# A windowed-attention and expert layer on one core: TensorE's order in a pair changed, keys spread by DMA

## The chip, the cores and the metric

The kernel runs on one core of one Trainium2 chip. The metric is the device time of an execution in microseconds (us). The kernel before took 372.56 us as the median of three runs, which lay between 372.09 and 373.84 us.

## The reference, cut to what matters

The input is x with 8 batches of 512 tokens of 128 features, all in float32. A layer norm is followed by attention with 16 heads of 8 features. Each token sees itself and the 31 tokens before it. The result is projected and added to x. A second layer norm follows, and a feed-forward stage: one shared gated block for all tokens, and one of eight router choices for each token, of which seven are experts and the eighth is none.

```
qkv = x @ W_qkv + b_qkv
q, k, v = ...                                   # each [b, 16 heads, t, 8]
scores = einsum('bnid,bnjd->bnij', q, k) / sqrt(8)
mask = (diff < 0) | (diff >= 32)
attn = softmax(where(mask, -inf, scores))
out = einsum('bnij,bnjd->bnid', attn, v) ... @ W_out + b_out
x = x + out
x = x + 2 * top_value * expert(norm(x)) + shared(norm(x))
```

## The kernel before, in words

There are five instruction streams, each written out in order in its own function; semaphores connect them. Nothing plans the order at run time: what stands first in a stream goes first. SP issues transfers, GpSimd (POOL) normalises and adds residuals, ScalarE (ACT) empties PSUM and takes exponentials, VectorE (DVE) finds maxima, transposes and divides, and TensorE (PE) multiplies.

**Tiles.** A batch has four tiles of 128 tokens. The attention works on pairs of tiles: pair p belongs to batch b = p // 2, and h = p % 2 says whether it is the first or the second pair of the batch. There are 16 pairs (NP), numbered from 0. Every 32 queries of a tile see 64 keys.

**One pair.** `scores(p)` puts the mask into PSUM (L1224) and adds query times key (L1234, 64 small products of 32x32). `find_max` takes the maxima of each half of the heads (L863). `shift_scores(p, half)` subtracts them in PSUM (L1246), and ScalarE's exponential of that half follows (L668). VectorE transposes the result (L893, `turn_probs`). `weigh_values(p)` makes 128 small products with the values (L1265). VectorE divides by the sums and transposes (`output`, L898 to L915), `project(p)` multiplies by the output weights (L1275), ScalarE empties that (L674), POOL adds it to x (`residual`, L430), and VectorE takes the statistics for the second norm (`moments_after`, L920). The PSUM tensor of the scores is used by every pair, so `scores(p + 1)` waits until both exponentials of pair p are done.

**The loop is skewed.** While pair p has its maxima taken, TensorE works on the value products of pair p - 1, and it projects pair p - 1 before it starts the scores of pair p + 1. In the kernel before, the order in a pair is: scores, then transposes or queries of a later batch, value products, first shift, values or keys of a later batch, second shift, projection.

**The jobs for a later batch.** These are `turn_x(n)` (four transposes of the normalised x, L1194), `queries(n)` (L1199), `keys(n)` (L1205) and `values(n)` (L1211). ScalarE empties each of them (`evict_xnT` L637, `evict_q` L643, `evict_k` L650, `evict_v` L660). In the kernel before, the transposes, keys and queries run two batches ahead (`b + 2`), and the values one batch ahead.

**Keys.** The scores multiply 32 features, which are four heads, at a time, so the keys stand in Kx once for each of the four places of a head in its group, with zeros in the rows of the other three. `evict_k` writes this with four activations of 128x512, each with a scale of one or zero for every row (`head_of`).

**Values.** `spread_values(n, half)` moves V to VD, in which each block of 32 queries has its two blocks of keys. It is eight transfers on SP for a half, which is what one pair needs. Behind each half SP issues two more transfers: loads of the experts' down weights while there are any, and then pads of the buffer of sorted rows (`load_or_pad`, L294 and L302; 26 in all for 32 places).

**GpSimd.** In each of the first ten iterations of its loop it adds a residual, splits expert weights in two parts (L438, L444), and in every second one normalises a coming batch (L416), when the batch before has been transposed.

**Behind the attention** come the router, the shared block for all batches, the scatter of the tokens to their experts, and the steps over the experts' tiles.

Of the kernel before, what the change touches and what calls it, by code (L numbers as in the profile page):

```python
# [8 lines left out]
def windowed_attention_top1_moe_kernel(  # L9
# [19 lines left out]
    ACT = mybir.ActivationFunctionType  # L29
# [3 lines left out]
    P = 128  # L33
# [35 lines left out]
    with ctx:  # L69
# [3 lines left out]
        def sb(name, shape, dt=f32):  # L73
            place[name] = nc.sbuf_base
            return ctx.enter_context(nc.sbuf_tensor(name, shape, dt))

        def sb_over(old, name, shape, dt=f32):

            return nc.alloc_sbuf_tensor_at(name, shape, dt, offset=place[old])

        def sem(name):
            return ctx.enter_context(nc.semaphore(name))
# [88 lines left out]
        xn2T_lo = sb_over("Kx", "xn2T_lo", [P, NT * P], f32r)  # L171

        xs = sb("xs", [P, RING, ROW])
        base = sb_over("xn", "base", [P, RING, D])
        logitsT = sb_over("xnT", "logitsT", [P, T])
        first_lo = sb_over("xn", "first_lo", [P, T], f32r)
# [30 lines left out]
        q_done, k_done, v_done = sem("q_done"), sem("k_done"), sem("v_done")  # L207
        q_ready, k_ready, v_ready = sem("q_ready"), sem("k_ready"), sem("v_ready")
        v_in = [sem(f"v_in{h}") for h in range(2)]
        s_done, max_done, shifted = sem("s_done"), sem("max_done"), sem("shifted")  # L210
        exp_done, pt_done, pv_done = sem("exp_done"), sem("pt_done"), sem("pv_done")
        rden_done, on_done, ot_done = sem("rden_done"), sem("on_done"), sem("ot_done")
# [49 lines left out]
        def _(sp):  # L262
# [12 lines left out]
            def spread_values(n, half):  # L275
# [14 lines left out]
                    VD[0:BLK, first : 2 * half + 2, 0, 0, :, :], V[P - BLK :, n % 2, first - 1 : 2 * half + 1, :, :]  # L290
                ).then_inc(v_in[half], 16)

            def load_down(e):
                sp.dma_start(  # L294
                    down_sb[:, e, :].rearrange("p (c d) -> p c d", d=D), w_down[e, :, :].rearrange("(c p) d -> p c d", p=P)
                ).then_inc(experts_in[2], 16)
# [22 lines left out]
                    write_pads(piece)  # L319

            for n in range(B):
                for half in range(2):
                    spread_values(n, half)
                    load_or_pad()
                    load_or_pad()
# [22 lines left out]
        def _(pool):  # L348
# [173 lines left out]
            for p in range(EARLY):  # L522
                b, h = divmod(p, PPB)
                residual(p)
                split(p, False)
                if h == 1 and b + 3 < B:
                    normalise(b + 3)
                split(p, True)
                if h == 1 and b + 2 < B:
                    add_bias(b + 2)  # L530
# [81 lines left out]
        def _(act):  # L612
# [33 lines left out]

            def evict_k(n, odd):
                act.wait_ge(k_done, n + 1)
                for h in range(HPG):
                    last = nc.scalar.activation(  # L650
                        Kx[:, odd, h, BLK:], psB[:, :], ACT.Identity, bias=bk_of[:, h : h + 1], scale=head_of[:, h : h + 1]
                    )
                last.then_inc(k_ready, 1)
# [10 lines left out]
            def exponentials(p, half):  # L664
                act.wait_ge(shifted, p * HALVES + half + 1)
                if p > 0:
                    act.wait_ge(pt_done, (p - 1) * HALVES + half + 1)
                nc.scalar.activation(Pr[:, half, :], psS[:, half, :], ACT.Exp, scale=SCALE).then_inc(exp_done, 1)  # L668
# [33 lines left out]
                act.wait_ge(pv_done, NT)  # L702
                nc.scalar.copy(xn2T_hi[:, b * T : (b + 1) * T], xn2T[:, b * T : (b + 1) * T]).then_inc(xn2T_hi_ready, 1)

            def pair(p, edge=None):

                b, h = divmod(p, PPB)
                odd = b % 2
                exponentials(p, 0)
                exponentials(p, 1)  # L710
                if p > 0:
                    evict_proj(p - 1)
                if p == 0:
                    evict_xnT(1)
                    evict_q(1, 1, first=True)
                    evict_k(1, 1)
                elif p == 1:
                    evict_v(1, 1, first=True)
                    evict_xnT(2)
                    evict_k(2, 0)  # L720
                    evict_q(2, 0)
                elif h == 0 and b + 1 < B:
                    evict_v(b + 1, 1 - odd)
                    if b + 2 < B:
                        evict_xnT(b + 2)
                elif h == 1 and b + 2 < B:
                    evict_k(b + 2, odd)
                    evict_q(b + 2, odd)

            for p in range(NP - 3):  # L730
                pair(p)
# [76 lines left out]
        def _(dve):  # L808
# [123 lines left out]
            for p in range(NP):  # L932
                find_max(p, 0)
                find_max(p, 1)
                if p > 0:
                    output(p - 1)
                turn_probs(p, 0)
                turn_probs(p, 1)
                if p > 0:
                    moments_after(p - 1)  # L940
            output(NP - 1)

# [243 lines left out]
        def _(pe):  # L1186
# [27 lines left out]
            def scores(p):  # L1214
                b, h = divmod(p, PPB)
                if h == 0:
                    pe.wait_ge(q_ready, b + 1)
                    pe.wait_ge(k_ready, b + 1)
                if p > 0:
                    pe.wait_ge(exp_done, p * HALVES)  # L1220
                for j in range(NJ):
                    for g in range(NG):
                        r = slice(g * BLK, (g + 1) * BLK)
                        mm(  # L1224
                            psG[j * BLK : (j + 1) * BLK, g, :], pick_h[r, :],
                            mask_h[r, 0 if h == 0 and j == 0 else 1, :, :],
                            start=True, stop=False, skip_group_check=True,
                        )
                for t in range(TPP):
                    for j in range(NJ):  # L1230
                        at = (h * TPP + t) * P + j * BLK
                        for g in range(NG):
                            r = slice(g * BLK, (g + 1) * BLK)
                            last = mm(  # L1234
                                psG[j * BLK : (j + 1) * BLK, g, t * HPG * KEYS : (t + 1) * HPG * KEYS],
                                Qx[r, b % 2, at : at + BLK], Kx[r, b % 2, :, at : at + KEYS],
                                start=False, stop=True, skip_group_check=True,
                            )
                last.then_inc(s_done, 1)
# [9 lines left out]
                    )  # L1249
                last.then_inc(shifted, 1)  # L1250

            def weigh_values(p):

                b, half = divmod(p, PPB)
                pe.wait_ge(pt_done, (p + 1) * HALVES)
                if p > 0:
                    pe.wait_ge(on_done, p)
                    pe.wait_ge(proj_ready, p)
                pe.wait_ge(v_in[half], 16 * 2 * NJ * b + 16 * 2 * NJ)
                for t in range(TPP):  # L1260
                    for hh in range(HPG):
                        for c in range(2):
                            for g in range(NG):
                                at = (((g % GPH) * TPP + t) * HPG + hh) * KEYS + c * BLK
                                last = mm(  # L1265
                                    psO[g * BLK : (g + 1) * BLK, t, hh * NJ * VW : (hh + 1) * NJ * VW],
                                    PT[:, g // GPH, at : at + BLK], VD[:, half * TPP + t, c, :, g * HPG + hh, :],
                                    start=(c == 0), stop=(c == 1),
                                )
                    last.then_inc(pv_done, 1)  # L1270

            def project(p):
                pe.wait_ge(ot_done, p + 1)
# [127 lines left out]
            shift_scores(0, 1)  # L1401
            turn_x(1)
            scores(1)
            queries(1)
            keys(1)
            weigh_values(0)
            shift_scores(1, 0)
            values(1)
            shift_scores(1, 1)
            project(0)  # L1410
            turn_x(2)
            scores(2)
            keys(2)
            queries(2)
            weigh_values(1)
            for p in range(2, NP):
                b, h = divmod(p, PPB)
                shift_scores(p, 0)
                if h == 0 and b + 1 < B:
                    values(b + 1)  # L1420
                if h == 1 and b + 2 < B:
                    keys(b + 2)
                if p >= NP - 2:
                    turn_rows(2 * (p - NP + 2) + 1)
                shift_scores(p, 1)
                project(p - 1)
                if p + 1 < NP:
                    scores(p + 1)
                if h == 0 and b + 2 < B:
                    turn_x(b + 2)  # L1430
                if h == 1 and b + 2 < B:
                    queries(b + 2)
                if p >= NP - 3:
                    turn_rows(2 * (p - NP + 3))
                if p == NP - 1:
                    route_wide()
                    pe.wait_ge(weights_split, 4)
                    pe.wait_ge(shared_in[2], 16)
                    shared_up(0, 0, first=True)
                weigh_values(p)  # L1440
            shared_up(0, 1, first=True)
            project(NP - 1)
            turn_rows(5)
# [137 lines left out]
```

## Time and profile before

| what | value |
|---|---|
| median of three runs | 372.56 us |
| lowest and highest | 372.09, 373.84 us |
| time of the profiled execution | 372.02 us |
| its span, from first to last instruction | 370.0 us |
| mean granted clock of TensorE | 0.97 |
| TensorE busy | 318.3 us (86%) |
| VectorE busy | 221.9 us (60%) |
| ScalarE busy | 167.8 us (45%) |
| GpSimd busy | 171.4 us (46%) |

The span is the stretch from the first to the last instruction on the core, and the time of the execution is 2.0 us longer. A busy share is over the whole span. The attention lies in the first 155 us or so; the stages behind it have other limits, so the shares of the table are no measure for the attention alone. The issues of SP are not in the table, as the profile does not count them as busy time.

### The profile page before, as it was taken

What the parts mean: (1) busy time and instruction counts of PE and PEld (TensorE: products, weight loads), DVE (VectorE), ACT (ScalarE), POOL (GpSimd) and SP (SyncE); (2) the same over time, 40 slices, a digit from 0 to 9 for tenths busy, and PEclk for the clock granted to TensorE, in tenths of its full rate; (3) what the DMA queues carried; (4) which work ended last, traced back from release to release, by engine and by line L of the source; (5) the groups of instructions that cost most, each with busy time, mean ns of one, the idle gap of its engine ahead of it and who ended that gap; (6) DMA issues with size and microseconds to landing.
All of it is one profiled execution on the core that took longest, in us unless ns stands there. A gap on an engine that the chain in (4) does not pass through costs nothing. (4 is left out here: it accounts for less than half of the span.)

```text
span 370.0 us, 12446 instructions
## 1 busy us (share of the span) xinstructions
PE 318.3 (86%) x5014; PEld 263.4 (71%) x5014; DVE 221.9 (60%) x505; ACT 167.8 (45%) x289; POOL 171.4 (46%) x240
## 2 busy tenths in 40 slices
PE   8978877878777868898767999998999999999980
PEld 8746555666565646696646888877999999999970
DVE  3976778777778788589451333334555554555440
ACT  1647664646474564665130222213555455445530
POOL 6652364452538563677475444463343333333331
PEclk9989999999999999999898999998999999999995
DMA  8974343344333311000012111212223222322200
GB/s 208 356 239 117 90 110 96 103 124 124 101 93 107 94 40 38 3 3 2 22 66 89 58 58 60 78 56 73 67 65 81 71 64 66 81 62 66 74 8 0
DMA packets 40425, 30.66 MB, mean 83 GB/s; under 512 B 5792, under 2 KB 36772, under 8 KB 40370
## 3 DMA queue, kind: packets, MB, share of 16 engines
q1 hardware_dynamic: 36800, 23.17, 22.7%
q0 software_dynamic: 2880, 6.43, 4.9%
q8 instruction: 41, 0.67, 0.8%
q10 hardware_dynamic: 690, 0.26, 0.4%
q14 instruction: 14, 0.11, 0.1%
HBM read 13.72 MB, written 11.95 MB: 69 GB/s over the span
## 5 line engine op out<-in xcount | busy, mean ns | idle before, releaser
L600 POOL DMA_INDIRECT out<-y,tok_u x38 | 37.3, 982 | 72.0 <-DVE y L1159 72.0
L1174 DVE SCALAR_TENSOR_TENSOR Pr<-psS,xs,PT 128x256 f32<-128x256 f32 x76 | 33.3, 480 | 46.0 <-PE psS L1496 45.7
L986 DVE TENSOR_TENSOR hT<-psS,PT 128x512 f32<-128x512 f32 x32 | 22.1, 691 | 41.5 <-PE psO L1394 30.2
L668 ACT ACTIVATE Pr<-psS 128x1024 f32<-128x1024 f32 x32 | 32.4, 1024 | 28.6 <-PE psS L1246 28.6
L751 ACT ACTIVATE PT<-psS 128x512 f32<-128x512 f32 x32 | 19.1, 597 | 57.8 <-PE psS L1382 42.0
L893 DVE STREAM_TRANSPOSE PT<-Pr 128x1024 f32<-128x1024 f32 x32 | 39.5, 1241 | 7.2 <-ACT Pr L668 6.5
L1512 PEld LDWEIGHTS psB<-down_sb,Pr 128*128 128x128 f32 x304 | 40.4, 194 | 4.4 <-issue 1.0
L1512 PE MATMUL psB<-down_sb,Pr 128*128 x304 | 40.6, 277 | 0.8 <-ACT Pr L787 0.8
L863 DVE TENSOR_REDUCE row_max<-psS 128x16 fp32r<-128x1024 f32 x32 | 37.7, 1220 | 5.0 <-PE psS L1234 4.9
L430 POOL TENSOR_TENSOR rows<-rows,proj 128x256 f32<-128x256 f32 x15 | 11.0, 733 | 58.2 <-ACT proj L674 54.5
L1394 PE MATMUL psO<-down_sb,hT 128*128 128x128 f32 x224 | 29.9, 296 | 6.6 <-DVE hT L986 4.7
L1394 PEld LDWEIGHTS psO<-down_sb,hT 128*128 128x128 f32 x224 | 29.3, 211 | 7.9 <-DVE hT L986 5.6
L568 POOL DMA_INDIRECT sorted_rows<-rows,pos_u x24 | 23.0, 960 | 23.6 <-DVE rows L991 17.5
L1265 PEld LDWEIGHTS psO<-VD,PT 128*32 128x32 f32 x2048 | 21.4, 108 | 14.2 <-issue 13.8
L779 ACT CAST xsT<-psA 128x128 fp32r<-128x128 f32 x38 | 10.1, 265 | 46.3 <-PE psA L1475 46.3
L1265 PE MATMUL psO<-VD,PT 128*32 128x36 f32 x2048 | 24.3, 200 | 5.8 <-issue 5.8
L787 ACT COPY Pr<-psO 128x512 f32<-128x512 f32 x38 | 22.3, 587 | 10.0 <-PE psO L1527 10.0
L1246 PE MATMUL psS<-row_max,minus_ident 128*128 128x512 f32 x64 | 23.8, 456 | 2.5 <-DVE row_max L863 2.5
L1234 PE MATMUL psS<-Kx,Qx 32*32 32x256 f32 x1024 | 25.5, 388 | 0.0
L794 ACT ACTIVATE PT<-psS 128x512 f32<-128x512 f32 x38 | 22.7, 598 | 4.6 <-PE psS L1496 0.7
L575 POOL DMA_INDIRECT sorted_rows<-rows,half_pos_u x16 | 15.8, 990 | 16.7 <-DVE pos_u L1080 6.4
L1527 PE MATMUL psO<-ident,Pr 128*128 128x128 f32 x152 | 23.2, 274 | 0.4 <-DVE Pr L1174 0.4
(197 smaller groups left out, 698.3 us busy)
## 6 DMA issues: line engine op xcount, KB each, us to landing
sorted_rows<-pad_row SPq DMA_DIRECT2D x19, 264.0 KB
VD<-V SPq DMA_DIRECT2D x120, 36.0 KB, 2.3
xs<-sorted_rows SPq DMA_DIRECT2D x38, 66.0 KB, 2.0
base<-sorted_rows SPq DMA_DIRECT2D x38, 64.0 KB, 1.9
rows<-in_L_attn_x SPq DMA_DIRECT2D x8, 256.0 KB, 5.7
gate_sb<-in_L_ffn_w_gate SPq DMA_DIRECT2D x1, 1792.0 KB, 10.6
up_sb<-in_L_ffn_w_up SPq DMA_DIRECT2D x1, 1792.0 KB, 15.7
down_sb<-in_L_ffn_w_down SPq DMA_DIRECT2D x7, 256.0 KB, 3.8
```

Of the source, the lines that this page charges most:

```text
L568: pool.indirect_dma_start(out=sorted_rows, out_offset=bass.IndirectOffsetOnAxis(pos_u[:, g : g + 1], 0), in_=rows[:, g, :, :].rearrange("p ...
L600: pool.indirect_dma_start(out=out_list, out_offset=bass.IndirectOffsetOnAxis(tok_u[:, r : r + 1], 0), in_=y[:, r, :], in_offset=None, boun ...
L668: nc.scalar.activation(Pr[:, half, :], psS[:, half, :], ACT.Exp, scale=SCALE).then_inc(exp_done, 1)
L863: nc.vector.tensor_reduce(row_max[:, half, :], s, AX.X, ALU.max).then_inc(max_done, 1)
L893: nc.vector.transpose(PT[:, half, :], Pr[:, half, :]).then_inc(pt_done, 1)
L1174: nc.vector.scalar_tensor_tensor(out=hs[:, r % 2, h], in0=psS[:, r % 2, h], scalar=xs[:, q, GATE : GATE + 1], in1=sg[:, r % 2, h], op0=ALU ...
L1234: last = mm(psG[j * BLK : (j + 1) * BLK, g, t * HPG * KEYS : (t + 1) * HPG * KEYS], Qx[r, b % 2, at : at + BLK], Kx[r, b % 2, :, at : at + ...
L1246: last = mm(psG[:, half * GPH + n, :], minus_ident[:, :], m.unsqueeze(2).to_broadcast([P, HPB, KEYS]), start=False, stop=True, skip_group_ ...
L1265: last = mm(psO[g * BLK : (g + 1) * BLK, t, hh * NJ * VW : (hh + 1) * NJ * VW], PT[:, g // GPH, at : at + BLK], VD[:, half * TPP + t, c, : ...
L1394: last = mm(psO[:, 1, k * D : (k + 1) * D], hT[:, c, k * P : (k + 1) * P], down_sb[:, SHARED, c * D : (c + 1) * D], start=(c == 0), stop=( ...
L1512: last = mm(psB[:, 0:D], hsT[:, r % 2, c * P : (c + 1) * P], down_flat[:, bass.ds(at[r - 2] + c * D, D)], start=(c == 0), stop=(c == NC - 1),)
L1527: last = nc.tensor.transpose(psO[:, (r + 1) % 2, hidden], hs[:, (r + 1) % 2, hidden], ident[:, :])
```

## The change: what it does

On TensorE, `weigh_values` is cut in its two tiles, both of which now stand directly behind the scores of the next pair. One job of the next batch follows (transposes in a first pair, queries in a second), then both shifts, then another job of the next batch (keys, or values), then the projection. All four jobs are now one batch ahead. ScalarE's copies are put in matching places: xnT or the queries before the exponentials, keys or values behind them. In the last batch the transposes for the router stand where the jobs stood. On POOL, normalising goes ahead of the first part of the split. VectorE takes the statistics one pair later, up to pair 10.

From batch 2 on, ScalarE writes the keys once, to a new tensor K (in the place of xs, which is used only in the expert stage). SP then copies K to Kx with 16 transfers, one for each head, of 8 partitions with 512 elements each. The zeros in Kx are those that batches 0 and 1 left. In SP's order these 16 stand ahead of the values of the same batch. TensorE waits for all 16 before the first scores of the batch.

```diff
+        K = sb_over("xs", "K", [P, T])
...
+        k_in = sem("k_in")
...
+            def spread_keys(n):
+                sp.wait_ge(k_ready, n + 1)
+                sp.wait_ge(s_done, PPB * (n - 1))
+                for g in range(NG):
+                    for h in range(HPG):
+                        r = slice(g * BLK + h * HD, g * BLK + (h + 1) * HD)
+                        sp.dma_start(Kx[r, n % 2, h, BLK:], K[r, :]).then_inc(k_in, 16)
...
             for n in range(B):
+                if n >= 2:
+                    spread_keys(n)
                 for half in range(2):
                     spread_values(n, half)
                     load_or_pad()
...
             for p in range(EARLY):
                 b, h = divmod(p, PPB)
                 residual(p)
-                split(p, False)
                 if h == 1 and b + 3 < B:
                     normalise(b + 3)
+                split(p, False)
                 split(p, True)
                 if h == 1 and b + 2 < B:
                     add_bias(b + 2)
...
             def evict_k(n, odd):
                 act.wait_ge(k_done, n + 1)
+                if n >= 2:
+                    if n >= 3:
+                        act.wait_ge(k_in, 16 * NH * (n - 2))
+                    nc.scalar.activation(
+                        K[:, :], psB[:, :], ACT.Identity, bias=bqkv_sb[:, 1:2], scale=1.0
+                    ).then_inc(k_ready, 1)
+                    return
                 for h in range(HPG):
...
-            def pair(p, edge=None):
+            def pair(p):
 
                 b, h = divmod(p, PPB)
-                odd = b % 2
+                n, odd = b + 1, (b + 1) % 2
+                if h == 0 and 0 < p and n < B:
+                    evict_xnT(n)
+                if h == 1 and n < B:
+                    evict_q(n, odd, first=n < 2)
                 exponentials(p, 0)
                 exponentials(p, 1)
+                if p == 0:
+                    evict_xnT(n)
+                if h == 0 and n < B:
+                    evict_k(n, odd)
                 if p > 0:
                     evict_proj(p - 1)
-                if p == 0:
-                    evict_xnT(1)
-                    evict_q(1, 1, first=True)
-                    evict_k(1, 1)
-                elif p == 1:
-                    evict_v(1, 1, first=True)
-                    evict_xnT(2)
-                    evict_k(2, 0)
-                    evict_q(2, 0)
-                elif h == 0 and b + 1 < B:
-                    evict_v(b + 1, 1 - odd)
-                    if b + 2 < B:
-                        evict_xnT(b + 2)
-                elif h == 1 and b + 2 < B:
-                    evict_k(b + 2, odd)
-                    evict_q(b + 2, odd)
+                if h == 1 and n < B:
+                    evict_v(n, odd, first=n < 2)
 
             for p in range(NP - 3):
                 pair(p)
@@ -936,7 +949,11 @@
                     output(p - 1)
                 turn_probs(p, 0)
                 turn_probs(p, 1)
-                if p > 0:
+                if p > 5 * PPB:
+                    moments_after(p - 1)
+                elif p > 1:
+                    moments_after(p - 2)
+                if p == 5 * PPB:
                     moments_after(p - 1)
...
                 if h == 0:
                     pe.wait_ge(q_ready, b + 1)
                     pe.wait_ge(k_ready, b + 1)
+                    if b >= 2:
+                        pe.wait_ge(k_in, 16 * NH * (b - 1))
                 if p > 0:
                     pe.wait_ge(exp_done, p * HALVES)
...
-            def weigh_values(p):
+            def weigh_values(p, t):
 
                 b, half = divmod(p, PPB)
-                pe.wait_ge(pt_done, (p + 1) * HALVES)
...
+                if t == 0:
+                    pe.wait_ge(pt_done, (p + 1) * HALVES)
+                    if p > 0:
+                        pe.wait_ge(on_done, p)
+                        pe.wait_ge(proj_ready, p)
+                    pe.wait_ge(v_in[half], 16 * 2 * NJ * b + 16 * 2 * NJ)
+                for hh in range(HPG):
...
+                last.then_inc(pv_done, 1)
...
@@ -1401,43 +1420,36 @@
             shift_scores(0, 1)
             turn_x(1)
             scores(1)
-            queries(1)
             keys(1)
-            weigh_values(0)
-            shift_scores(1, 0)
-            values(1)
-            shift_scores(1, 1)
-            project(0)
-            turn_x(2)
-            scores(2)
-            keys(2)
-            queries(2)
-            weigh_values(1)
-            for p in range(2, NP):
+            for p in range(1, NP):
                 b, h = divmod(p, PPB)
+                n = b + 1
+                weigh_values(p - 1, 0)
+                weigh_values(p - 1, 1)
+                if n == B:
+                    turn_rows(2 * h)
+                elif h == 0:
+                    turn_x(n)
+                else:
+                    queries(n)
                 shift_scores(p, 0)
-                if h == 0 and b + 1 < B:
-                    values(b + 1)
-                if h == 1 and b + 2 < B:
-                    keys(b + 2)
-                if p >= NP - 2:
-                    turn_rows(2 * (p - NP + 2) + 1)
                 shift_scores(p, 1)
+                if n == B:
+                    turn_rows(2 * h + 1)
+                elif h == 0:
+                    keys(n)
+                else:
+                    values(n)
                 project(p - 1)
                 if p + 1 < NP:
                     scores(p + 1)
-                if h == 0 and b + 2 < B:
-                    turn_x(b + 2)
-                if h == 1 and b + 2 < B:
-                    queries(b + 2)
-                if p >= NP - 3:
-                    turn_rows(2 * (p - NP + 3))
-                if p == NP - 1:
-                    route_wide()
-                    pe.wait_ge(weights_split, 4)
-                    pe.wait_ge(shared_in[2], 16)
-                    shared_up(0, 0, first=True)
-                weigh_values(p)
+            turn_rows(NJ)
+            route_wide()
+            pe.wait_ge(weights_split, 4)
+            pe.wait_ge(shared_in[2], 16)
+            shared_up(0, 0, first=True)
+            for t in range(TPP):
+                weigh_values(NP - 1, t)
             shared_up(0, 1, first=True)
             project(NP - 1)
             turn_rows(5)
```

## Rows read from the trace of the kernel before

**Rows 1.** Windows: busy time per engine, PEclk, DMA share, GB/s; three stretches.
```profile
20.00:22.00 2.00, 0.39 (x22) 0.00 (x0) 1.74 (x7) 0.93 (x1) 0.65 (x2) 1.00 1.04 387
...
24.00:26.00 2.00, 1.74 (x22) 1.09 (x29) 1.48 (x2) 1.54 (x3) 0.60 (x2) 0.50 0.31 78
...
28.00:137.00 109.00, 86.21 (x2928) 62.89 (x2920) 84.75 (x131) 63.46 (x95) 53.04 (x78) 1.00 0.36 100
```

**Rows 2.** Timeline of TensorE: start us, us, engine line op, tiles, count [idle before].
```profile
26.19 1.93 PE L1234 MATMUL psS<-Kx,Qx 32*32 32x256 f32 x64
...
35.71 0.44 PE L1224 MATMUL psS<-mask_h,pick_h 32*32 32x512 bf16 x16 [0.33 <-ACT Pr L668]
...
93.60 0.44 PE L1224 MATMUL psS<-mask_h,pick_h 32*32 32x512 bf16 x16 [0.67 <-ACT Pr L668]
93.83 1.55 PE L1234 MATMUL psS<-Kx,Qx 32*32 32x256 f32 x64
96.95 0.66 PE L1194 MATMUL psA<-ident,xn 128*128 128x128 f32 x4 [1.58 <-POOL xn L416]
97.54 1.35 PE L1265 MATMUL psO<-VD,PT 128*32 128x36 f32 x128
98.82 0.70 PE L1246 MATMUL psS<-row_max,minus_ident 128*128 128x512 f32 x2
...
102.01 0.44 PE L1224 MATMUL psS<-mask_h,pick_h 32*32 32x512 bf16 x16 [0.76 <-ACT Pr L668]
...
103.71 1.12 PE L1199 MATMUL psA<-xnT,wqkv_sb 128*128 128x512 f32 x2
...
134.88 0.44 PE L1224 MATMUL psS<-mask_h,pick_h 32*32 32x512 bf16 x16 [0.58 <-ACT Pr L668]
```

**Rows 3.** Timeline of ScalarE: exponentials of two pairs, keys.
```profile
32.74 1.03 ACT L668 ACTIVATE Pr<-psS 128x1024 f32<-128x1024 f32 x1
...
100.84 1.02 ACT L668 ACTIVATE Pr<-psS 128x1024 f32<-128x1024 f32 x1 [0.27 <-PE psS L1246]
...
102.02 2.80 ACT L650 ACTIVATE Kx<-psB,bk_of,head_of 128x512 f32<-128x512 f32 x4
```

**Rows 4.** Timeline of VectorE in one pair.
```profile
95.41 2.36 DVE L863 TENSOR_REDUCE row_max<-psS 128x16 fp32r<-128x1024 f32 x2 [0.22 <-PE psS L1234]
...
100.61 2.53 DVE L893 STREAM_TRANSPOSE PT<-Pr 128x1024 f32<-128x1024 f32 x2 [0.32 <-ACT Pr L668]
103.07 0.44 DVE L920 BATCH_NORM_STATS2 stats<-rows 128x6 f32<-128x128 f32 x2
```

**Rows 5.** Transfers by line: issue ns min/median/max, first and last start.
```profile
L282 SPq DMA_DIRECT2D VD<-V x64: 585/597/1709, 19.5 to 143.2; - x64
...
DMA to landing us min/median/max: 1.9/2.3/3.5
...
L330 SPq DMA_DIRECT2D xs<-sorted_rows x38: 319/432/1602, 238.3 to 347.4; - x38
...
L335 SPq DMA_DIRECT2D base<-sorted_rows x38: 319/320/432, 254.0 to 349.9; - x38
...
L616 ACTq DMA_DIRECT2D bout_sb<-in_L_attn_b_out x1: 537/537/537, 2.3 to 2.3; - x1
```

**Rows 6.** Timeline of SP's queue.
```profile
24.58 0.59 SPq L289 DMA_DIRECT2D VD<-V  x1
...
36.35 1.24 SPq L282 DMA_DIRECT2D VD<-V  x2
...
51.55 1.24 SPq L282 DMA_DIRECT2D VD<-V  x2
...
83.11 1.25 SPq L282 DMA_DIRECT2D VD<-V  x2
...
89.27 1.09 SPq L302 DMA_DIRECT2D sorted_rows<-pad_row  x2
90.61 1.26 SPq L282 DMA_DIRECT2D VD<-V  x2
```

More of the change, by code:

```diff
@@ L1250, in shift_scores @@
                 last.then_inc(shifted, 1)
-            def weigh_values(p):
+            def weigh_values(p, t):
                 b, half = divmod(p, PPB)
-                pe.wait_ge(pt_done, (p + 1) * HALVES)
[L1256 to L1270, printed above, removed]
+                if t == 0:
[5 more added lines that the diff above has]
+                for hh in range(HPG):
+                    for c in range(2):
+                        for g in range(NG):
+                            at = (((g % GPH) * TPP + t) * HPG + hh) * KEYS + c * BLK
+                            last = mm(
+                                psO[g * BLK : (g + 1) * BLK, t, hh * NJ * VW : (hh + 1) * NJ * VW],
+                                PT[:, g // GPH, at : at + BLK], VD[:, half * TPP + t, c, :, g * HPG + hh, :],
+                                start=(c == 0), stop=(c == 1),
+                            )
+                last.then_inc(pv_done, 1)
             def project(p):
```

## Prediction

> **What bounds the kernel now.** I read the windows first, to see which engine is full in the attention part (28 to 137 us): TensorE is busy for 86.21 of 109 us, VectorE for 84.75, and the granted clock is 1.00 [rows 1]. Two engines near 80% and none at 100% mean a chain that passes from one to the other, so I read TensorE's order of time next [rows 2]. A pair of query tiles goes from one scores run to the next: 93.60 to 102.01, 8.4 us. In it TensorE is idle before the scores (0.67 us, for the second exponential) and again before the transposes of the next batch (1.58 us, "<-POOL xn"): the scores end at 95.38, the value products start only at 97.54, and the shift that frees the exponentials at 98.82. The other kind of pair holds no such wait; its shift stands behind the queries (1.12 us at 103.71) and the value products. ScalarE shows the loop closing: the second exponential ends at 101.86 and the next mask product starts 0.15 us later [rows 3]. The 12 pairs from 35.71 to 134.88 take 8.26 us each. VectorE's work in a pair is 2.36 (maxima), 2.53 (transposes) and 0.44 us (statistics) [rows 4], and with the division of the heads 84.75 us over 13.2 pairs [rows 1], so 6.4 us a pair, and some 6.7 with its gaps. It is the floor.
>
> Then the queue that nobody waits for today. SP issues a half of VD as eight transfers; each holds SP for 0.60 us (median 597 ns on L282) [rows 5]. Eight of them take 6.16 us (83.11 to 89.27), which is 0.77 each: a gap of 0.04 and one longer issue in about eight. The two pad writes behind them end at 90.36 and the next half starts at 90.61 [rows 6]. A half with its pads therefore costs 7.5 us of SP in a pair of 8.2. SP is nine tenths full without being on any chain, since the values are wanted late. The timeline of SP from 36.35 to 51.55 says the same: two halves with their two slots each in 15.2 us [rows 6]. This is the view that decides the case.
>
> **The change, part by part.**
> *TensorE's order.* Value products directly behind the scores, the job for the next batch behind them, both shifts in one run. In a transposing pair, the wait of 1.58 us goes, because the batch turned there was normalised one batch earlier than it is wanted: normalising takes 1.74 us and now has a whole pair of slack. What is late next: scores end, 2.0 us of value products and transposes (1.35 + 0.66), shift 0.6, two exponentials 2.04, latencies 0.2, scores 1.98, some 6.9 us, level with VectorE's 6.7. In a query pair the sum has 1.12 in place of 0.66: 7.4. The second shift no longer stands behind keys or values, worth the 0.27 us for which ScalarE waited before its second exponential [rows 3]. Mean 7.2 instead of 8.2: this part alone would give 1.0 us a pair. ScalarE's copies of xnT and of the queries (0.6 to 0.7 us) now precede the exponentials; they lie beside the shift, and cost at most 0.1. The statistics a pair later are hidden beside the exponentials.
>
> *Keys.* From batch 2 on, one activation to K instead of four to Kx: of the 2.80 us at 102.02 [rows 3] 2.1 go, on an engine that is not late: nothing. Added for each of batches 2 to 7: 16 transfers on SP of 8 partitions by 2 KB, and TensorE waits for all of them before the batch's first scores. Six blocks of 16, 96 issues. Issue cost is not shown for this form. The bounds: below, 0.32 us (L335's rows, 320 ns median) [rows 5]; above, 0.60. The rows near it are split: L330 has 0.43, the one-row load on ScalarE's queue 0.54, and the VD transfer of one tile (18 KB, plain rows on both sides, SBUF to SBUF) 0.59 at 24.58 [rows 5, 6]. The last is nearest: same queue, same memory on both sides, and it costs as much as VD's transfers of twice its size, so size and dimensions do not set the price, and one row against 128 doesn't lower it either. I take 0.60, so 0.75 with the gap and the longer issues (mean of twelve halves): 16 x 0.75 = 12.0 us a block. From a last issue to landing I take L282's 2.3 us, which is 1.7 after the block's end.
>
> *Where these stand in SP's queue.* The block for batch n is behind batch n-1's second VD half and its slots, and ahead of batch n's two halves. The second half must wait for value products of the pair before; it can't be issued early.
>
> A sentence apart: the Trainium skill, "DMA: Bandwidth & Descriptors", section "Issuing engines are not separate DMA queues", says that a sequencer's time to start a transfer is usually small beside the transfer. By it the spread would be nearly free, and the first rival's time would come out. The trace disagrees here: 0.60 us of issue against 2.3 us to landing, in a queue of one engine, where the issues add up and the landings overlap.
>
> **The sum.** *Start.* Until the first exponential of pair 1 (32.74) little moves, as the four activations for batch 1 now stand ahead of it as before. The second follows at once (it has no values or second shift to wait for) and ends at 34.7, so the scores of pair 2 start at 34.75, not at 35.71 [rows 2], and the values of batch 1 are ready at 35.7. SP starts their halves then and is done 15.2 us later, at 50.9. Block 2 (keys of batch 2, ready at about 42) runs 50.9 to 62.9 and lands at 64.6. Without it the scores of pair 4 would be wanted at about 49: TensorE stands for 15 us.
> *Period.* Let L be the landing. SP ended the block at L-1.7, issues the first half and slots to L+5.8, and the second to L+13.3. TensorE has ended the value products that the second half waits for at L+3.6, and K for the next batch is ready at L+8.7, both earlier. So SP never waits and the period is its own work: 12.0 + 7.5 + 7.5 = 27.0 us a batch, against 16.4 now. Landings: 64.6, 91.6, 118.6, 145.6, 172.6 (batch 6), and batch 7 at 198.1, since one pair of pad slots is then used up.
> *End.* The scores of pair 14 start at 198.1; in the trace they start at 134.88 [rows 2]: +63.2. Behind it the two last pairs, the router and the experts keep their order, up to one transpose job moved ahead of value products. They gain perhaps 0.5 us in pair 14 and lose about as much to a lower clock: the trace shows 0.50 granted at 24 to 26 us, after TensorE was idle for most of 20.4 to 22.5 [rows 1], and the scores there took 1.93 us instead of 1.55 [rows 2]. With 13 us of idling in each batch this low level (1.2 GHz) will return six times, but five of them lie beside SP's work. The profiled execution took 372.0 us (span 370.0), 0.5 below the median of 372.6. So 372.0 + 63.2 + 0.5 for that offset: about 436 us.
>
> **Rivals.**
> *Cheap issue, the other side: faster (chance 0.02).* The two orders on TensorE then decide: about 1.0 us in each of 12 pairs plus 1.0 at the start, 372.6 - 13 = 359 us. It needs the 16 issues to fit in what SP has left of two pairs: 16.4 - 15.0 = 1.4 us, so 0.09 us each. For it: only that the form is unseen. Against: no issue of any form in this trace is under 0.319 us. An issue above 0.09 us turns the gain off and the queue on; at about 0.2 us it has eaten the gain. The skill's rule above is this rival.
> *Same mechanism, smaller price (0.30).* Key issues cost 0.43, or 0.32 with the gap and long issues 0.55 to 0.47: blocks of 8.8 to 7.5 us, six of them 19 to 27 us less, so 417 to 409 us. For it: L330 and L335, plain rows with few dimensions. Against: the 18 KB transfer.
> *The clock joins in (0.10).* If TensorE stays at 1.2 GHz through both pairs behind each landing, a pair grows from 7.2 to some 11 us, value products end after L+5.8, SP waits about 1.5 us a batch and the last two pairs take 4 us more: 436 + 6 x 1.5 + 4 = 449. Against it: in this trace a low stretch ended soon after work came back, by 28 us the clock was 1.00.
>
> **How the numbers follow.** Forecast (SP bound at VD's price) 0.58, predicted time 436. With 0.02 for faster and 0.10 for the clock, 0.30 for the smaller price, the range goes from the cheapest issue seen (409) to just short of the clock case (447). What can be told from no change is 0.5%, about 1.9 us; between 359 and 409 only an issue cost lies that no row shows, so slower 0.97, same 0.01, faster 0.02.
>
> **What would show it.** SP's queue without gaps from 50 to about 200 us; 96 issues on the key line, each 0.60; before every even pair from pair 4, TensorE idle for about 13 us until a transfer lands; the same part of SP 27 us long per batch; K's activation 0.7 us; no wait of TensorE for POOL's xn; within a batch, pairs of 7 to 7.4 us. Wrong would be the forecast if a key issue were under 0.2 us, if the scores waited for q or k of ScalarE rather than a transfer, or if the second VD half were issued late by a wait.

## The result and the profile after

The changed kernel takes 435.6 us (median of ten runs, 432.4 to 439.1) beside 373.0 for the kernel before in the same session; the ratio is 1.169, 95% interval 1.164 to 1.175. The profiled execution has a span of 432.1 us, 62.1 more than before. The forecast was 436 us.

First what TensorE waited for from 30 to 220 us (engine, line, releaser: total, times, longest):

```profile
PE psS L1243 <- DMA Kx<-K: 66.4, 6, 14.0
...
PE psO L1284 <- issue: 9.4, 10, 1.8
...
PE psS L1243 <- ACT Pr L687: 2.6, 7, 0.7
```

One wait, six times, is 66.4 us, and it is the wait that the change added: the scores of the first pair of batches 2 to 7. The wait for POOL's xn [rows 2] is gone. SP's queue explains its length:

```profile
50.06 0.51 SPq L312 DMA_DIRECT2D sorted_rows<-pad_row  x1
50.66 10.83 SPq L301 DMA_DIRECT2D Kx<-K  x16
61.60 1.34 SPq L284 DMA_DIRECT2D VD<-V  x2
...
76.24 2.41 SPq L312 DMA_DIRECT2D sorted_rows<-pad_row  x2
78.75 10.76 SPq L301 DMA_DIRECT2D Kx<-K  x16
89.61 1.33 SPq L284 DMA_DIRECT2D VD<-V  x2
```

```profile
104.38 10.77 SPq L301 DMA_DIRECT2D Kx<-K  x16
...
130.99 10.77 SPq L301 DMA_DIRECT2D Kx<-K  x16
...
157.37 10.77 SPq L301 DMA_DIRECT2D Kx<-K  x16
...
182.94 10.75 SPq L301 DMA_DIRECT2D Kx<-K  x16
```

There is no gap around the blocks: pads, 16 keys, values, without a pause. From 50 to 193 us SP waits for TensorE only once, for 1.1 us at 148.5. A block takes 10.8 us, and from one to the next it is 28.1, 25.6, 26.6, 26.4 and 25.6 us, 26.5 on average. One transfer of keys holds SP for (issue ns, min/median/max):

```profile
L301 SPq DMA_DIRECT2D Kx<-K x96: 624/625/762, 50.7 to 193.1; - x96
```

TensorE in the first batch that waits and the one behind it, where [rows 2] stood before:

```profile
48.53 0.61 PE L1294 MATMUL psO<-wout_sb,OT 128*128 128x128 f32 x4
63.11 0.66 PE L1243 MATMUL psS<-mask_h,pick_h 32*32 32x512 bf16 x16 [13.96 <-DMA Kx<-K]
63.49 2.49 PE L1253 MATMUL psS<-Kx,Qx 32*32 32x256 f32 x64
...
71.55 0.44 PE L1243 MATMUL psS<-mask_h,pick_h 32*32 32x512 bf16 x16 [0.27 <-ACT Pr L687]
...
91.12 0.66 PE L1243 MATMUL psS<-mask_h,pick_h 32*32 32x512 bf16 x16 [11.65 <-DMA Kx<-K]
...
195.31 0.66 PE L1243 MATMUL psS<-mask_h,pick_h 32*32 32x512 bf16 x16 [9.55 <-DMA Kx<-K]
```

The block of batch 2 is issued by 61.5, and the scores start 1.6 us later, when its last transfer has landed. The six waits are 9.6 to 14.0 us long, 11.1 on average. Pair 14's scores start at 195.31 instead of 134.88 [rows 2]: 60.4 us later. Behind that point the changed kernel needs 236.8 us and the kernel before 235.1, so 1.7 us more; together they are the 62.1 of the span. The clock is seen in the windows (the columns of [rows 1]):

```profile
48.00:62.00 14.00, 1.14 (x11) 0.95 (x9) 2.74 (x4) 2.25 (x4) 2.68 (x4) 0.61 0.25 64
62.00:66.00 4.00, 2.89 (x87) 1.67 (x91) 0.00 (x0) 0.00 (x0) 0.00 (x0) 0.50 0.21 46
66.00:80.00 14.00, 11.77 (x368) 9.14 (x368) 11.10 (x17) 5.96 (x10) 5.51 (x8) 0.92 0.38 111
```

TensorE is idle for nearly all of 48 to 62 us and works in the next four at a granted clock of 0.50, the 1.2 GHz level: the 64 score products take 2.49 us instead of 1.55. In the second pair they take 1.59 again (71.78), and the mean from 66 to 80 us is 0.92. After the other five waits they take 2.42 to 2.61 us.

### The profile page after: what moved, and what is told of

Same layout as the page of the kernel before. It is cut to its first block and busy times, and to the rows that moved or that the text cites. A ratio compares the mean times of both kernels' runs of the same rounds, so it can differ in the third digit from the quotient of the medians.

```text
span 432.1 us, 12541 instructions
## 1 busy us (share of the span) xinstructions
PE 325.7 (75%) x5014; PEld 269.5 (62%) x5014; DVE 220.7 (51%) x505; ACT 152.6 (35%) x271; POOL 171.9 (40%) x240
## 5 line engine op out<-in xcount | busy, mean ns | idle before, releaser
L1243 PE MATMUL psS<-mask_h,pick_h 32*32 32x512 bf16 x256 | 8.9, 479 | 69.4 <-DMA Kx<-K 66.4
L1243 PEld LDWEIGHTS psS<-mask_h,pick_h 32*32 32x32 bf16 x256 | 2.7, 91 | 72.5 <-issue 68.2
L906 DVE STREAM_TRANSPOSE PT<-Pr 128x1024 f32<-128x1024 f32 x32 | 38.1, 1226 | 12.9 <-ACT Pr L687 12.7
L1284 PEld LDWEIGHTS psO<-VD,PT 128*32 128x32 f32 x2048 | 24.1, 117 | 20.9 <-issue 17.7
L1284 PE MATMUL psO<-VD,PT 128*32 128x36 f32 x2048 | 27.4, 209 | 10.2 <-issue 9.4
L649 ACT COPY xnT<-psA 128x512 f32<-128x512 f32 x8 | 4.7, 584 | 85.8 <-PE psA L1211 85.8
L1413 PE MATMUL psO<-down_sb,hT 128*128 128x128 f32 x224 | 31.1, 305 | 4.5 <-DVE hT L1003 4.5
L1413 PEld LDWEIGHTS psO<-down_sb,hT 128*128 128x128 f32 x224 | 30.5, 220 | 5.8 <-DVE hT L1003 5.4
L687 ACT ACTIVATE Pr<-psS 128x1024 f32<-128x1024 f32 x32 | 31.2, 1025 | 2.6 <-PE psS L1265 2.6
L1253 PE MATMUL psS<-Kx,Qx 32*32 32x256 f32 x1024 | 31.1, 486 | 0.0
```

Source lines behind the costliest of these rows:

```text
L906: nc.vector.transpose(PT[:, half, :], Pr[:, half, :]).then_inc(pt_done, 1)
L1253: last = mm(psG[j * BLK : (j + 1) * BLK, g, t * HPG * KEYS : (t + 1) * HPG * KEYS], Qx[r, b % 2, at : at + BLK], Kx[r, b % 2, :, at : at + ...
L1284: last = mm(psO[g * BLK : (g + 1) * BLK, t, hh * NJ * VW : (hh + 1) * NJ * VW], PT[:, g // GPH, at : at + BLK], VD[:, half * TPP + t, c, : ...
L1413: last = mm(psO[:, 1, k * D : (k + 1) * D], hT[:, c, k * P : (k + 1) * P], down_sb[:, SHARED, c * D : (c + 1) * D], start=(c == 0), stop=( ...
```

## The experiments

The times are medians beside runs of the kernel before on the same chip, and the ratio to it stands with its 95% interval. The medians of before were 371.4 to 373.4 us. One kernel's profiled executions differed by up to 5.6 us (spans 362.2 and 367.8), so a span alone settles no case of a per cent; ratios do.

**Is the loss SP's total, or the place or size of the keys?** Five kernels.

*Only the keys by transfer, on the kernel before (jobs two batches ahead).*
```diff
             for n in range(B):
+                if n >= 2:
+                    spread_keys(n)
...
+                    if b >= 2:
+                        pe.wait_ge(k_in, 16 * NH * (b - 1))
```


> The kernel before with only the keys spread by transfers; its jobs stay two batches ahead, so the keys are ready 8 us earlier. Theory (SP's total of issues sets the period): about 26 us a batch as in the changed kernel, 425 to 436 us. Rival (it is the place of the key block, too close to its use, that costs): with 8 us more slack most of the wait goes, 372 to 385 us.

431.3 us, ratio 1.158 (1.152 to 1.165). The blocks start at 51.59, 77.85, 103.94, 130.73, 155.86 and 181.20, so 25.9 us apart on average. ScalarE writes K as soon as the block before has landed, which is some 8 us earlier than in the changed kernel; sooner it can't, since K has one buffer and the copy itself waits for the transfers:

```profile
63.88 0.69 ACT L664 ACTIVATE K<-psB,bqkv_sb 128x512 f32<-128x512 f32 x1 [10.69 <-DMA Kx<-K]
```

K is ready 13.3 us before SP comes to block 3 (77.85), against 6.7 us in the changed kernel (72.07 and 78.75), and TensorE still waits. The rival falls: late keys aren't the cause. The block kept its place in SP's queue, ahead of the values of its batch; no run moved it there.

*Eight of the 16 transfers.*
```diff
-                    for h in range(HPG):
+                    for h in range(2):
```


> The changed kernel with 8 of the 16 key transfers of a batch; the keys of half of the heads are left out from batch 2 on. Theory: a block takes 5.4 us instead of 10.8, six blocks 32 us less, about 403 us. Rival (landing latency or dependencies set the wait, not the number of issues): 425 us or more.

402.2 us, ratio 1.079 (1.075 to 1.084). A block is 5.4 us, but for one with a longer issue:

```profile
72.30 6.15 SPq L301 DMA_DIRECT2D Kx<-K  x8
...
93.57 5.44 SPq L301 DMA_DIRECT2D Kx<-K  x8
...
114.27 5.43 SPq L301 DMA_DIRECT2D Kx<-K  x8
```

*All 16, with a quarter of the columns.*
```diff
-                        sp.dma_start(Kx[r, n % 2, h, BLK:], K[r, :]).then_inc(k_in, 16)
+                        sp.dma_start(Kx[r, n % 2, h, BLK : BLK + P], K[r, 0:P]).then_inc(k_in, 16)
```


> The changed kernel with all 16 key transfers, each of them with 128 of its 512 columns; three quarters of the keys are left out from batch 2 on. Theory (a transfer costs SP its issue, whatever its size): block still 10.8 us, about 435 us. Rival (bytes or DMA engines are the limit): the blocks shrink, 415 us or less.

434.7 us, ratio 1.160 (1.151 to 1.169), blocks of 10.76 us in the median. A quarter of the bytes costs what all of them cost. The issue on SP is as long as with all columns (ns, min/median/max):

```profile
L301 SPq DMA_DIRECT2D Kx<-K x96: 624/625/762, 50.4 to 194.3; - x96
```

The two runs together leave the number of issues as the price.

*The 19 pad writes behind all values, keys as in the changed kernel.*
```diff
                 for half in range(2):
                     spread_values(n, half)
-                    load_or_pad()
-                    load_or_pad()
+                    load_down_only()
+            for piece in pads:
+                sp.wait_ge(pad_ready, 1)
+                write_pads(piece)
```


> The changed kernel with all 16 key transfers, and the 19 pad writes issued behind all values. These have nothing to do with keys; only SP's queue is shared. Theory (SP's total sets the period): 17 to 19 issues of 0.6 to 0.75 us leave the queue, 11 to 14 us less than the changed kernel: 421 to 425 us, period about 22.6 us instead of 25.7. Rival (the key block's own length and place set the wait): 433 us or more.

421.1 us, ratio 1.130 (1.122 to 1.138). The middle blocks start at 75.39, 98.95, 123.25 and 146.94, 23.9 us apart (22.6 expected; SP now has waits of 0.7 to 1.5 us for value products between its halves, so its queue is no longer quite full). Taking work that has nothing to do with keys out of SP's queue brings the keys sooner, as the theory of a full queue says.

*Eight transfers from SP, eight from ScalarE's queue.*
```diff
+                if h == 0 and 2 <= n < B:
+                    act.wait_ge(k_ready, n + 1)
+                    act.wait_ge(s_done, PPB * (n - 1))
+                    for g in range(NG):
+                        for hh in range(2):
+                            r = slice(g * BLK + hh * HD, g * BLK + (hh + 1) * HD)
+                            act.dma_start(Kx[r, n % 2, hh, BLK:], K[r, :]).then_inc(k_in2, 16)
```


> The changed kernel with its 16 key transfers divided: 8 issued by SP and 8 by ScalarE, behind its copy of the projection. Same bytes, same 16 transfers, complete keys. Theory (a transfer costs the queue that issues it): SP's block is 5.4 us as with eight transfers, period about 20.4 us, 400 to 405 us, unless ScalarE's 5 us delay the next exponentials, which stand 3.5 to 5 us later. Rival (the transfers share something behind the queues): 425 us or more.

In ScalarE's stream these lines stand behind the copy of the projection. 404.7 us, ratio 1.089 (1.081 to 1.097), with all keys moved. It is the time of eight transfers within 2.5 us. So the price is per queue that issues. On ScalarE it is not free either; eight hold it for 5.3 us:

```profile
92.24 5.32 ACTq L748 DMA_DIRECT2D Kx<-K  x8
97.66 0.69 ACT L656 ACTIVATE Qx<-psA,bqkv_sb 128x512 f32<-128x512 f32 x1 [5.19 <-PE psA L1225]
```

**What is the new order worth by itself?** The prediction said 1.0 us a pair.

*The order alone.* The changed kernel with the four activations to Kx and no `spread_keys`.
```diff
-                if n >= 2:
-                    nc.scalar.activation(
-                        K[:, :], psB[:, :], ACT.Identity, bias=bqkv_sb[:, 1:2], scale=1.0
-                    ).then_inc(k_ready, 1)
-                    return
...
-                    spread_keys(n)
...
-                        pe.wait_ge(k_in, 16 * NH * (b - 1))
```


> The changed kernel with the keys as before: four activations to Kx, no transfers of K. Theory (the whole loss is SP's queue, and TensorE's new order is a gain by itself): pairs of 7.2 to 7.5 us instead of 8.26, so 359 to 363 us, no wait of TensorE for POOL's xn, SP nine tenths full. Rival (the new order costs something too, for instance the copies of xnT and of the queries ahead of the exponentials): 370 us or more.

375.5 us, ratio 1.004 (0.998 to 1.011): nothing gained. The forecast for this part was wrong, and the rival's time came, though not for the copies it named. The value products' row in TensorE's groups from 28 to 150 us (count | busy, mean ns | idle before) says where the gain went:

```profile
L1273 PE MATMUL psO<-VD,PT 128*32 128x36 f32 x1920 | 23.9, 201 | 19.1 <-issue 11.0 <-ACT proj L684 8.1
```

In the kernel before, the same row reads:

```profile
L1265 PE MATMUL psO<-VD,PT 128*32 128x36 f32 x1920 | 22.8, 200 | 5.8 <-issue 5.8
```

So 13.3 us of idle time are new in front of or inside the value products, 8.1 for a copy on ScalarE and the rest pauses for nothing that the profile shows. What was forecast to go did go: the wait for xn (7.9 us) and 3.6 of the 9.5 us for the exponentials:

```profile
L1194 PE MATMUL psA<-ident,xn 128*128 128x128 f32 x24 | 3.9, 284 | 7.9 <-POOL xn L416 7.9
L1224 PE MATMUL psS<-mask_h,pick_h 32*32 32x512 bf16 x224 | 6.4, 384 | 9.5 <-ACT Pr L668 9.5
```

```profile
L1232 PE MATMUL psS<-mask_h,pick_h 32*32 32x512 bf16 x224 | 6.4, 384 | 5.9 <-ACT Pr L678 5.9
```

The first two rows are the kernel before, the third the order alone. New idle time in one place took back what the others gave. ScalarE and TensorE at one such place:

```profile
59.05 2.80 ACT L660 ACTIVATE Kx<-psB,bk_of,head_of 128x512 f32<-128x512 f32 x4
...
61.70 0.41 ACT L684 COPY proj<-psO 128x256 f32<-128x256 f32 x1
...
62.37 1.09 PE L1273 MATMUL psO<-VD,PT 128*32 128x36 f32 x100 [1.37 <-ACT proj L684]
```

The projection's copy stands behind the keys' 2.80 us, and the value products, now directly behind the scores, may write PSUM only after that copy. It is six waits like this one.

*The projection's copy first.*
```diff
+                if p > 0:
+                    evict_proj(p - 1)
                 if h == 0 and n < B:
                     evict_k(n, odd)
-                if p > 0:
-                    evict_proj(p - 1)
```


> The new order with the keys as four activations, and the projection's copy on ScalarE put ahead of them instead of behind. Theory (the order alone gained nothing because TensorE's value products waited six times 1.37 us for a copy that stood behind 2.8 us of keys): those waits go, 6 x 1.37 = 8 us less than the order alone, ratio to before about 0.98 (365 to 368 us). Rival (the waits are beside pauses of TensorE in the value products that come anyway): ratio 0.995 or more.

370.1 us, ratio 0.991 (0.987 to 0.995). The wait for the copy is gone, but the ratio fell by half of what was expected, from 1.004 to 0.991: the pauses grew from 11.0 to 13.9 us, and 2.2 us are a new wait for the values.

*One activation to K, no transfers.*
```diff
-                if n >= 2:
-                    spread_keys(n)
...
-                    if b >= 2:
-                        pe.wait_ge(k_in, 16 * NH * (b - 1))
```


> The changed kernel with its single activation to K and without any transfer to Kx; the keys of batches 2 to 7 are left out. Theory (all of the loss is transfers, and the single activation removes the wait for the projection's copy): about as with the projection's copy first, ratio 0.975 to 0.985. Rival (the order costs by itself): 1.00 or more.

370.6 us, ratio 0.992 (0.986 to 0.997), as with the copy first, and like it less of a gain than expected (0.975 to 0.985). It is the changed kernel without its transfers: from 0.992 to 1.169, or 65 us, is what the 96 transfers cost.

**What are the pauses?** *Pads behind, with the copy first,* run twice.


> The same, and the 19 pad writes of the sorted buffer issued behind all values instead of between them. Theory (the pads' bytes, 264 KB each at 300 to 350 GB/s, hold up TensorE's instruction fetches of 16 KB and so make the pauses inside the value products): the pauses shrink to under 4 us, ratio about 0.96 (358 us). Rival (the pauses are a matter of fetch latency alone): same as with the pads between, ratio about 0.98.

> A second run of the kernel with the projection's copy first and the pads behind, for an interval. It is the best candidate: ratio to before 0.975 to 0.99.

368.9 us both times; the second gave the ratio 0.994 (0.991 to 0.997). That is above both numbers expected of the first run (0.96 and 0.98) and the range expected of the second. The pauses stay (12.8 and 13.2 us), so the pads' traffic doesn't make them: this theory falls. Their places tell more. Each row here is TensorE going on with a run of 128 value products after a pause (first run of this kernel):

```profile
53.44 0.73 PE L1280 MATMUL psO<-VD,PT 128*32 128x36 f32 x60 [1.75 <-issue]
61.62 0.46 PE L1280 MATMUL psO<-VD,PT 128*32 128x36 f32 x28 [1.39 <-issue]
70.73 0.60 PE L1209 MATMUL psA<-ident,xn 128*128 128x128 f32 x4 [1.69 <-issue]
84.48 0.82 PE L1280 MATMUL psO<-VD,PT 128*32 128x36 f32 x67 [1.07 <-issue]
92.39 0.52 PE L1280 MATMUL psO<-VD,PT 128*32 128x36 f32 x35 [1.21 <-issue]
101.17 0.27 PE L1280 MATMUL psO<-VD,PT 128*32 128x36 f32 x6 [1.52 <-issue]
```

60, 28, then the end of the run, and 67, 35, 6 are the products left at each pause. Between pauses in neighbouring pairs lie 254 to 255 matmuls, counted through all groups of the timeline. From 70.73 to 84.48, with one pair without a pause between, they are 381. Within one, all are multiples of 127, and so are the distances between pauses one batch apart in the kernel before (509 and 380). In the order alone, with the copy first, without transfers and in both runs here the counts 60, 28, 67 come back. The pauses belong to places in the instruction stream, not to data. The page of the profile has a queue for that:

```profile
q8 instruction: 41, 0.67, 0.8%
```

41 packets of 16 KB for 5014 matmuls is one per 122, about the 127 between the places. Asked in windows of 0.2 us, the trace also has the time of each packet: in this kernel packets start at 51.3, 59.1, 68.3, 82.3, 90.1 and 98.5 us, and the six pauses above end 2.1 to 2.7 us after them. In the kernel before, seven pauses end 2.4 to 2.9 us after such a packet, and with the pads still between the values (the copy first), five end 2.3 to 3.6 us after one. Other packets are followed by no pause; most of them start while TensorE is at large products. I read the pauses as TensorE waiting for its instructions. Two runs test it.

*Half of the value products (from pair 1 on), rest as above.*
```diff
-                for hh in range(HPG):
+                for hh in range(HPG if p == 0 else 2):
```


> Projection's copy first, pads behind, keys as four activations, and from pair 1 on only half of the value products (two of four heads of each group, the others are left out). The products left out are 15 x 64, at 11 ns each 11 us. Theory (the pauses are instruction supply): with a quarter of the pair's instructions gone the pauses fall from 12.8 us to under 4 us, so the time falls by 16 to 20 us against the same kernel with all of them, to about 346 us. Rival (pauses belong to waits for data): they stay, and the time falls by 8 to 11 us only, about 355 us.

356.4 us, ratio 0.962 (0.955 to 0.968): 12.5 us less than with all, so by the time alone the rival (about 355) would have won. The profile says otherwise:

```profile
L1280 PE MATMUL psO<-VD,PT 128*32 128x36 f32 x1088 | 13.5, 200 | 11.5 <-DMA VD<-V 7.9 <-issue 3.6
```

The pauses fell to 3.6 us, as for instruction supply; but some pairs of under 7 us outran SP, which needs about as long for a half of VD, and a new wait of 7.9 us for the values gave that back. Pauses may also hide in these waits, so the fall alone doesn't prove the theory. The instruction queue fell with the 960 products left out, from 41 packets to 34, while the other engines' instructions stayed as many:

```profile
q8 instruction: 34, 0.56, 0.7%
```

So at least most of this queue is TensorE's.

*The next batch's job back between scores and value products.*
```diff
-                weigh_values(p - 1, 0)
-                weigh_values(p - 1, 1)
                 if n == B:
                     turn_rows(2 * h)
...
                 else:
                     queries(n)
+                weigh_values(p - 1, 0)
+                weigh_values(p - 1, 1)
```


> Projection's copy first, pads behind, keys as four activations, and the transposes or queries of the next batch back between the scores and the value products. Theory (TensorE's instruction supply: scores and value products are 208 small products in a row, and the pauses sit at fixed places of its instruction stream): with 0.6 to 1.1 us of large products between, the pauses of about 12 us shrink to 6 to 9 us, and the time stays within 0.7% of the kernel with them in one run. Rival (the pauses come from what value products wait for, VD or PSUM): the pauses stay at about 12 us and the time too.

361.6 us, ratio 0.971 (0.965 to 0.978), the fastest of the kernels that leave nothing out, and by the ratios 2.3% under the same kernel with the value products directly behind the scores. The pauses shrank as expected (9.4 us from 13.2, and the 2.0 before a transpose gone), but the time moved more than the 0.7% expected: the two account for 5.8 of the 7.3 us. The new order's headline, value products behind the scores, is thus the part that costs. What is left of the order (the jobs one batch ahead, the two shifts in one run, POOL's and ScalarE's matching orders), with the projection's copy first and the pads behind, gains 2.9%; no run says what each of these is worth. A pair is 7.47 us there (34.10 to 131.21 over 13 pairs), 7.93 with the value products first, and 8.26 before.

That instruction supply makes the pauses rests on their places, on the packets' count and times and on these two runs; no run changed the fetch itself, so the cause is likely and not shown.

## Why the prediction was right, point by point

*SP is nine tenths full and nobody waits for it.* Right, and the step that decided. The five experiments on SP's total, forecast with the block of 10.8 us already known, came out in the range forecast or within 1 us of the number (431.3, 402.2, 434.7, 421.1 and 404.7 us).

*An issue costs 0.60 us whatever its size.* Right: 0.625, and the quarter-size transfer costs the same. The VD transfer of 18 KB was the right row to lean on, and the cheaper rows of xs and base were not. The term of 0.75 with longer issues was too large: the longest of the 96 took 0.76, so a block was 10.8 us instead of 12.0. The halves of VD with their slots took 15.7 instead of 15.0.

*The schedule.* Start of block 2: 50.9 forecast, 50.66 measured. Period 27.0 against 26.5. Landing of batch 7: 198.1 against 195.3. Shift at pair 14: +63.2 against +60.4. The end: 0 against +1.7. The sum is 63.2 against 62.1: the shift came out 2.8 us too large and the end 1.7 too small. Within the period, too, a block 1.2 us too long met halves 0.7 too short. So the nearness of 436 to 435.6 is partly luck.

*The order is worth 1.0 us a pair.* Wrong by itself, and hidden in the changed kernel because SP set the period. The sign named for it, pairs of 7 to 7.4 us within a batch, did not come even in the changed kernel: from the first scores of a batch to the second it is 8.2 to 9.2 us, with about 1 us for the lower clock and up to 1.4 us of pauses in it. Two steps of it failed. The keys' 2.1 us on ScalarE were costed at nothing since ScalarE isn't late; with the value products moved up, the copy behind them is on the path: 8.1 us of waits, of which some 5 us of time came back with the copy first. And the pauses of 5.8 us in the value products stood in the trace before and were left out of the sum; they more than doubled once the fast products followed each other without a gap. The rival at 359 us would for that reason have been wrong even with free transfers: without any transfer the time is 370.6.

*The clock joins in.* The low level came back after each wait, as expected, and the scores of the second pair already ran at full speed. Five of six such stretches lay beside SP's work. At pair 14 the mask and score products took 1.0 us longer than in pair 15, which is over half of the 1.7 us by which the end was late; a pause of 1.4 us in its value products stands beside it.

*The rule of the Trainium skill.* The Trainium skill, "DMA: Bandwidth & Descriptors", section "Issuing engines are not separate DMA queues", also says that issuing from several engines saves the sequencer's time. That half this case bears out: with two queues 30.9 us came back. The half on which a rival was built, that this time is usually small beside the transfer, does not hold for 96 transfers of 16 KB: a quarter of the bytes changed nothing.

## What to carry to other kernels

Before adding transfers, add up the issues of the queue that will carry them against the length of the loop; a queue on which nobody waits may be nine tenths full, and a small transfer costs it as much as a large one of its kind. An engine with idle time is not a place where the order is free: ask what stands behind a long instruction and who will want it sooner after the change. When a gain does not appear, split the change: here the transfers cost 18%, and behind the order's gain of nothing stood one arrangement of the same parts that gains 2.9%.

## What the runs showed of the hardware that I had not expected

A transfer of 8 partitions by 2 KB, or by 512 bytes, within SBUF holds SP for 0.625 us, and 0.675 from start to start. From ScalarE's queue it is 0.632, and eight take 5.3 us. TensorE pauses for 0.2 to 2.7 us at fixed places of its instruction stream, inside or just behind runs of small products (32 columns, 11 ns apart): 5.8 us in all in the kernel before, 13.9 in the order alone with the copy first, 9.4 with one job in front of them. Where they were counted, the places lie a multiple of 127 matmuls apart, and TensorE goes on 2.1 to 3.6 us after a packet of the instruction queue has started.
